# Attention with the values as the stationary operand, normalised before the value product, unrolled and skewed over three batches

**Profile.** How to read it: one execution, slowest core, us unless ns; L and a number is a source line. 1 busy time by engine, 2 the same in 40 slices (tenths; PEclk the granted TensorE clock), 3 DMA queues, 4 the chain that set the end, 5 groups by cost and what they waited for, 6 DMA issues and landing times.

```text
span 679.1 us, 13257 instructions
## 1 busy us (share of the span) xinstructions
PE 644.6 (95%) x4404; PEld 554.8 (82%) x4404; DVE 511.1 (75%) x1350; ACT 370.4 (55%) x676; POOL 258.3 (38%) x277
## 2 busy tenths in 40 slices
PE   1699999999999999999999999899999999999997
PEld 0468878788788798797897887888989989999996
DVE  4676887889888888888888897756798975564554
ACT  3366665655645655656557456445555445444442
POOL 2654957545546447356455454303110110110100
PEclk9899999999999999999999999969999999999999
DMA  8300000000000000000000000000000001000001
GB/s 311 96 1 28 2 28 27 1 27 27 0 27 3 24 27 0 27 27 0 27 27 0 0 0 0 1 1 1 1 1 1 0 32 63 32 14 17 31 22 41
DMA packets 15656, 16.90 MB, mean 25 GB/s; under 512 B 784, under 2 KB 14608, under 8 KB 15632
## 3 DMA queue, kind: packets, MB, share of 16 engines
q1 hardware_dynamic: 15344, 15.99, 7.1%
q10 hardware_dynamic: 288, 0.60, 0.3%
HBM read 12.40 MB, written 4.19 MB: 24 GB/s over the span
## 4 chain that ended last, share of the span: by engine, by line
PE 74%; DVE 8%; issue 6%; ACT 5%; POOL 2%; DVEq 0%; ACTq 0%; POOLq 0%
PE bank L264 21%; PE bank L486 15%; PE bank L470 14%; PE bank L363 10%; PE bank L351 4%; PE bank L330 2%; DVE qk L613 1%; PE bank L309 1%; DVE probT L635 1%; PE bank L378 1%; PE bank L459 1%; ACT prob L1023 1%; PE bank L320 1%; POOL w_lo L1239 1%; DVE cn L582 1%
## 5 line engine op out<-in xcount | busy, mean ns | idle before, releaser
L363 PEld LDWEIGHTS bank<-v_aug,probT 128*128 128x128 f32 x1024 | 126.2, 194 | 7.9 <-DVE probT L635 3.9
L363 PE MATMUL bank<-v_aug,probT 128*128 128x65 f32 x1024 | 130.3, 273 | 2.4 <-DVE probT L635 0.7
L1023 ACT ACTIVATE prob<-prob,mn 128x512 f32<-128x512 f32 x128 | 85.5, 715 | 37.7 <-DVE mn L628 37.7
L628 DVE CUSTOM_DVE_ANT_0 prob<-bank,maskb 128x512 f32<-128x512 f32 x128 | 83.2, 688 | 25.5 <-PE bank L264 24.2
L1113 ACT ACTIVATE prob<-bank,vecs_sb 128x512 f32<-128x512 f32 x72 | 49.5, 688 | 86.7 <-PE bank L470 86.2
L786 DVE TENSOR_TENSOR h_lo<-prob,h_hi 128x512 fp32r<-128x512 f32 x72 | 56.8, 789 | 48.6 <-ACT h_hi L1118 47.3
L1030 ACT COPY probT<-bank 128x512 f32<-128x512 f32 x64 | 37.3, 583 | 83.4 <-PE bank L351 83.3
L486 PE MATMUL bank<-w_hi,h_hi 128*128 128x256 f32 x288 | 82.1, 285 | 0.5 <-ACT h_hi L1118 0.5
L351 PE MATMUL bank<-vecs_sb,prob 128*128 128x128 f32 x512 | 80.7, 280 | 0.0
L486 PE MATMUL bank<-w_lo,h_hi 128*128 128x256 f32 x288 | 80.4, 279 | 0.0
L486 PE MATMUL bank<-w_hi,h_lo 128*128 128x256 f32 x288 | 80.3, 279 | 0.0
(11 more groups left out here) (162 smaller groups left out, 1519.5 us busy)
## 6 DMA issues: line engine op xcount, KB each, us to landing
x_all<-in_x SPq DMA_DIRECT2D x16, 256.0 KB, 2.8
out<-x_all SPq DMA_DIRECT2D x7, 512.0 KB, 2.9
c_in<-in_ctx_in SPq DMA_DIRECT2D x16, 192.0 KB, 2.7
x_all<-in_w SPq DMA_DIRECT2D x2, 1152.0 KB, 12.6
sq<-in_w_lat SPq DMA_DIRECT2D x1, 768.0 KB, 7.7
row_b<-in_rows ACTq DMA_DIRECT2D x1, 512.0 KB, 6.1
prob<-in_w_ctx SPq DMA_DIRECT2D x1, 512.0 KB, 8.4
mask_all<-in_mask SPq DMA_DIRECT2D x1, 512.0 KB, 9.2
```

Of the source, the lines that this page charges most:

```text
L363: last = pe.matmul(o_bank[:, h * (DH + 1):(h + 1) * (DH + 1)], probT[:, u % 4, k, :], v_aug[p][:, k, h, :], start=(k == 0), stop=(k == KT ...
L628: dve.tensor_tensor_reduce(prob[:, u, :], s_bank[u % 2][:, :], maskb[p][:, :], 1.0, BIG, ALU.add, ALU.min, mn[:, u:u + 1]).then_inc(s_mask ...
L1023: act.activation(prob[:, u, :], prob[:, u, :], ACT.Exp, bias=mn[:, u:u + 1], scale=-1.0).then_inc(p_ready, 1)
```

**Starting point.**

- time, median of 3 runs (lowest to highest): 678.22 us (676.1 to 678.7)
- the profiled execution: its time, its span: 680.84 us, 679.1 us
- PE busy over the span: 644.6 us (95%)
- DVE busy: 511.1 us (75%)
- ACT busy: 370.4 us (55%)
- POOL (GpSimd) busy: 258.3 us (38%)
- share of the chain that ended last: PE, DVE, issue, ACT: 74%, 8%, 6%, 5%
- DVE, attention stretch: copy of latent values from PSUM: 678 ns, once per batch
- DVE: division of an output tile, and its reciprocal: 424 ns and 177 ns, twice per batch
- DVE: doubled 64 columns of the normalised context: 305 ns, twice per batch
- ACT: keeping a copy of the residual: 621 ns, once per batch

**Task.**

```python
xn = layernorm(x, ln_x_g, ln_x_b)              # context
ln = layernorm(latents, ln_l_g, ln_l_b)
q = ln @ Wq.T
kv = concatenate([xn @ Wkv.T, ln @ Wlkv.T], axis=1)     # 512 keys
k, v = kv[..., :256], kv[..., 256:]
q, k, v = split_heads(q), split_heads(k), split_heads(v)
attn = einsum('bhid,bhjd->bhij', rmsnorm(q) * SCALE, rmsnorm(k))
attn = softmax(where(full_mask, attn, -max))
out = einsum('bhij,bhjd->bhid', attn, v)
return out.transpose(0, 2, 1, 3).reshape(b, m, 256) @ Wo.T + bo
```

**Patch.** The value product is turned round: a head's 64 value columns are the stationary operand (128x64) and 256 queries of `probT` move, so the output is already transposed; the two heads of a pair write to the two halves of the output's partitions, in alternating instructions. As the sum is then needed per column, the probabilities are divided before they are transposed: the exponential accumulates its sum (`den`), DVE takes the reciprocal, and GpSimd multiplies each of the eight 128x512 units. The transposes of the output, its division and the column of ones are gone. The copy of the latent values moves from DVE to ACT, the mask's bias from GpSimd to DVE, the residual is added in place, and the context's last 64 columns are loaded twice. All loops of the attention are unrolled; a step holds the attention of batch t, the rest of batch t-1 and the front of batches t+1 and t+2. Units are ordered by pair of heads. The third score pair, both value products of the batch before and the fourth score pair stand one after another.

```diff
-            def weighted_values(t, u, p):
-                qt, h = divmod(u, HEADS)
-                pe.wait_ge(pt_even if u % 2 == 0 else pt_odd, 4 * t + u // 2 + 2)
...
+            def weighted_values(t, c):
+                p = t % 2
+                pe.wait_ge(pt_even, 4 * t + 2 * c + 3)
+                pe.wait_ge(pt_odd, 4 * t + 2 * c + 3)
...
                 for k in range(KT):
-                    last = pe.matmul(o_bank[:, h * (DH + 1):(h + 1) * (DH + 1)], probT[:, u % 4, k, :],
-                                     v_aug[p][:, k, h, :], start=(k == 0), stop=(k == KT - 1))
+                    for odd in range(2):
+                        h = 2 * c + odd
+                        last = pe.matmul(o_bank[DH * odd:DH * odd + DH, c * N:(c + 1) * N],
+                                         v_tok[p][:, k, h * DH:(h + 1) * DH], probT[:, h, k, :],
+                                         start=(k == 0), stop=(k == KT - 1))
                 last.then_inc(pv_done, 1)
...
+            def step(t):
+                ctx_transposes(t + 1)
+                k_transposes(t, 0)
+                k_transposes(t, 1)
+                prob_transposes(t - 1, 1)
+                prob_transposes(t - 1, 2)
...
+                project_qk(t + 1, 0)
+                project_v(t + 1)
+                scores(t, 0)
+                prob_transposes(t - 1, 4)
+                project_qk(t + 1, 1)
+                scores(t, 2)
+                prob_transposes(t - 1, 3)
+                prob_transposes(t - 1, 6)
...
+                project_ctx(t + 1, 0)
+                prob_transposes(t - 1, 5)
+                project_ctx(t + 1, 1)
+                prob_transposes(t - 1, 7)
+                scores(t, 4)
+                weighted_values(t - 1, 1)
+                weighted_values(t - 1, 0)
+                scores(t, 6)
+                q_transposes(t + 1)
+                lat_transposes(t + 2)
...
+                out_projection(t - 1, kind_bank["y"])
+                prob_transposes(t, 0)
...
+            def inverse_sums(t, u0):
+                dve.wait_ge(e_done, 8 * t + u0 + 2)
+                dve.reciprocal(rden[:, u0:u0 + 2], den[:, u0:u0 + 2]).then_inc(rden_s, 1)
...
+            def exponentials(t, u):
+                act.wait_ge(s_masked, 8 * t + u + 3)
+                act.activation(prob[:, u, :], prob[:, u, :], ACT.Exp, bias=mn[:, u:u + 1], scale=-1.0,
+                               accum_out=den[:, u:u + 1]).then_inc(e_done, 1)
...
+            def scale_prob(t, u):
+                if u % 2 == 0:
+                    pool.wait_ge(rden_s, 4 * t + u // 2 + 1)
+                pool.tensor_scalar(prob[:, u, :], prob[:, u, :], rden[:, u:u + 1], 1.0, ALU.mult, ALU.mult
+                                   ).then_inc(p_ready, 1)
```

More of the change, by code:

```diff
@@ L93, in build @@
         mask_all = sb("mask_all", [P, B * N], U8)
-        c_in = [sb(f"c_in{p}", [P, TT, DC]) for p in range(2)]
+        c_in = [sb(f"c_in{p}", [P, TT, DC + DH]) for p in range(2)]
         st6 = sb("st6", [P, 4, 6])
@@ L112, in build @@
         rr = sb("rr", [P, 6 * HEADS])
-        v_aug = [sb(f"v_aug{p}", [P, KT, HEADS, DH + 1]) for p in range(2)]
+        v_tok = [sb(f"v_tok{p}", [P, KT, D]) for p in range(2)]
         maskb = [sb(f"maskb{p}", [P, KEYS]) for p in range(2)]
@@ L215, in build, with of_batch, run, load @@
         block = ctx.enter_context(nc.Block())
+        def of_batch(op):
+            def run(b, *args, **kwargs):
+                if 0 <= b < B:
+                    op(b, *args, **kwargs)
+            return run
         @block.sync
         def _(sp):
[L220 to L224, removed]
+            def load(b):
+                p = b % 2
+                if b > 1:
+                    sp.wait_ge(ln_ready, b - 1)
+                t = slice(TT * b, TT * (b + 1))
+                sp.dma_start(x_all[:, t, :], x_t[:, t, :]).then_inc(batch_in[p], 16)
+                sp.dma_start(c_in[p][:, :, 0:DC], c_t[:, t, :]).then_inc(batch_in[p], 16)
+                sp.dma_start(c_in[p][:, :, DC:DC + DH], c_t[:, t, P:DC]).then_inc(batch_in[p], 16)
+            load(0)
             sp.dma_start(wlat_raw, w_lat.rearrange("(k p) n -> p k n", p=P)).then_inc(wlat_in, 16)
             sp.dma_start(wctx_raw, w_ctx.rearrange("(k p) n -> p k n", p=P)).then_inc(wctx_in, 16)
-            load(1, 1)
+            load(1)
             sp.dma_start(mask_all[:, :], mask.rearrange("(o b) n -> o (b n)", o=1).broadcast_to([P, B * N])).then_inc(mask_in, 16)
@@ L231, in _ @@
             sp.dma_start(w2_raw, w2.rearrange("(k p) n -> p k n", p=P)).then_inc(w2_in, 16)
[L232 to L242, removed]
+            for b in range(2, B):
+                if b == (TILES - 2 * HT) // TT:
+                    sp.wait_ge(w_lo_s, 2)
+                if b == (TILES - HT) // TT:
+                    sp.wait_ge(w_lo_s, 6)
+                load(b)
             with sp.Fori(0, PAIRS - 1) as g:
@@ L266, in split_products, with lat_transposes @@
                 return last
-            def front_transposes(f, need_ln, need_c):
+            @of_batch
+            def lat_transposes(f):
                 pe.wait_ge(ln_ready, f + 1)
-                take("lnT", need_ln)
+                if f:
+                    pe.wait_ge(rd["v01"], f)
                 for kt in range(2):
@@ L275, in front_transposes, with ctx_transposes @@
                 last.then_inc(ps["lnT"], 1)
-                take("cT", need_c)
+            @of_batch
+            def ctx_transposes(f):
+                if f:
+                    pe.wait_ge(rd["kv0"], f)
                 for kt in range(2):
@@ L286, in lat_pairs, with project_qk, project_v @@
                         for kt in range(2)]
[L288 to L291, removed]
+            @of_batch
+            def project_qk(f, j):
+                if j == 0:
+                    pe.wait_ge(lnT_lo_ready, f + 1)
+                    pe.wait_ge(rd["cT"], f + 1)
+                elif f:
+                    pe.wait_ge(rd["kT1"], f)
                 split_products(kind_bank[f"qk{j}"][:, :], lat_pairs(j, 0, 2 * D)).then_inc(ps[f"qk{j}"], 1)
-            def project_v(f, need):
-                take("v01", need)
+            @of_batch
+            def project_v(f):
+                if f:
+                    pe.wait_ge(rd["kT0"], f)
                 for j in range(TT):
@@ L298, in project_v, with project_ctx @@
                 last.then_inc(ps["v01"], 1)
[L300 to L313, removed]
+            @of_batch
+            def project_ctx(f, j):
+                if j == 0:
+                    pe.wait_ge(cT_stacked, f + 1)
+                    pe.wait_ge(cT_lo_ready, f + 1)
+                pe.wait_ge(rd[f"qk{j}"], f + 1)
+                t = slice(j * P, (j + 1) * P)
+                dst = kind_bank[f"kv{j}"][:, :]
+                pe.matmul(dst, cT_hi[:, 1, t], wctx_hi[:, 1, :], start=True, stop=False)
+                pe.matmul(dst, cT_hi[:, 1, t], wctx_lo[:, 1, :], start=False, stop=False)
+                pe.matmul(dst, cT_hi[:, 0, t], wctx_hi[:, 0, :], start=False, stop=False)
+                pe.matmul(dst, cT_hi[:, 0, t], wctx_lo[:, 0, :], start=False, stop=False)
+                pe.matmul(dst, cT_lo[:, t], wctx_hi[:, 0, :], start=False, stop=True).then_inc(ps[f"kv{j}"], 1)
+            @of_batch
             def q_transposes(f):
                 pe.wait_ge(lat_scaled, f + 1)
-                take("qT", ("kv1", f + 1))
+                pe.wait_ge(rd["kv1"], f + 1)
                 for c in range(2):
@@ L322, in q_transposes, with k_transposes @@
                 last.then_inc(ps["qT"], 1)
-            def k_transposes(f, c, need):
-                if c == 0:
+            @of_batch
+            def k_transposes(f, c):
+                if c:
+                    pe.wait_ge(rd["qT"], f + 1)
+                else:
                     pe.wait_ge(ctx_scaled, f + 1)
-                take(f"kT{c}", need)
+                    if f + 1 < B:
+                        pe.wait_ge(rd["lnT"], f + 2)
+                    else:
+                        pe.wait_ge(rd["v01"], f + 1)
                 for t in range(KT):
@@ L526, in ffn @@
                     outputs(g, m, each=not more and m == HT - 1)
-            weighted_values(B - 1, 0, 1)
-            attend(B - 1, 1, range(2, 4))
-            for kt in range(2):
-                z_transposes(0, kt, first=True)
-            attend(B - 1, 1, range(4, 9))
+            def step(t):
[4 more added lines that the diff above has]
+                prob_transposes(t - 1, 2)
+                if t == -1:
+                    pe.wait_ge(wlat_lo_s, 1)
+                project_qk(t + 1, 0)
[6 more added lines that the diff above has]
+                prob_transposes(t - 1, 6)
+                if t == -1:
+                    pe.wait_ge(wctx_lo_s, 1)
+                project_ctx(t + 1, 0)
[8 more added lines that the diff above has]
+                lat_transposes(t + 2)
+                if t == 1:
+                    pe.wait_ge(wo_lo_s, 1)
```

(269 more changed lines are left out.)

383 lines of the change are left out of this document (103 added, 280 removed).

**Outcome.** Run time went down by 4.2%.

The changed kernel takes 649.71 us (median of 4 runs, 648.63 to 650.72) against 678.32 us before: a ratio of 0.9584, with a 95% interval of 0.9559 to 0.961. That is 28.6 us less, where 48 us less was forecast.

What follows compares the result with a forecast made beforehand. The prediction took TensorE to bound the attention: a batch falls from 26.6 to 23.4 us, sixteen gains of 3.2 us give 678 - 51 = 627 us, and a longer fill makes it 630 us, between 604 and 660 us.

Steps and rivals of the forecast that it cites:

- 3.5 us side by side and 7.0 us one after another: Attention's new value product on TensorE, per batch: 16 matmuls of two instructions each; side by side was expected.
- a price of 0.22 us for an fp32 instruction with 256 moving columns: TensorE in the value product: estimated from fp32 transposes of 128 columns at 0.11 us each.
- 3.5 us per batch off TensorE's path: TensorE in attention: 6.6 us of old value product plus 0.45 us of output transposes, less 3.5 us of new product.
- the 23.4 us for a batch: Attention batch: down from 26.6 us, a gain of 3.2 us, with TensorE at 23.1 us and three engines above 20 us.
- GpSimd's load: GpSimd per batch: 15.2 us before, 6 to 7 us more for eight multiplications of 512 columns, about 21 us.
- VectorE's: VectorE's load per batch: 22.6 us, less about 2.5 us, plus about 1.0 us for reciprocals and mask's bias, near 21 us.
- 16 batches of 3.2 us: Whole attention: sixteen batches save 51 us, taking 678 us to 627 us.
- a slightly longer fill: Start of the deeper pipeline: raises the forecast from 627 us to 630 us.
- The strongest way to the other side: Column halves do not overlap, GpSimd's multiplications take twice as long, delaying transposes: 27.5 us per batch, 693 us; slower: 0.10.

**Why the prediction held, and where it was off.**

**The main cause of the gain is that the two heads of a pair run side by side in the two halves of TensorE's columns.** The value product of a batch fell from 6.9 us to 3.61 us. With the same instructions, sizes and order but both heads in one half, it took 7.02 us and the kernel 700.16 us (one run) instead of 650. The prediction had 3.5 us side by side and 7.0 us one after another, from a price of 0.22 us for an fp32 instruction with 256 moving columns; the trace shows 216 ns. Side by side is 7.02 / 3.61 = 1.94 times as fast. The Trainium skill's page "TensorE: Matmul & The Clock Gate" states in its Part 3, on packing small matmuls, that a matmul with fewer than 128 output rows leaves part of the array idle, and that several such matmuls run concurrently when each has its own tiles of it. The trace agrees for two halves of the columns.

**TensorE's work fell further than was said.** The prediction took 3.5 us per batch off TensorE's path: 3.1 us of the value product and the 0.45 us of the output's transposes. In a full batch its busy time fell by 26.5 - 22.1 = 4.4 us. A small part of the difference lies in the value product: the prediction took eight units at 0.83 us, 6.6 us, but the last two stand together and take 222.89 - 221.06 = 1.83 us, so the eight took 6.86 us. The larger part, 0.7 us, lies in the score pairs, which stopped briefly in the old order; such stops do not count as idle. The timeline of PE of the kernel before:

```profile
203.54 0.80 PE L264 MATMUL bank<-zT_hi,h_hi 64*128 64x512 f32 x2
...
204.74 0.66 PE L351 MATMUL bank<-vecs_sb,prob 128*128 128x128 f32 x4
205.45 0.50 PE L264 MATMUL bank<-zT_hi,h_hi 64*128 64x512 f32 x1
...
206.06 0.49 PE L264 MATMUL bank<-zT_hi,h_hi 64*128 64x512 f32 x1
...
206.96 0.50 PE L309 MATMUL bank<-wctx_hi,cT_hi 128*128 128x512 f32 x1
...
221.06 2.00 PE L363 MATMUL bank<-v_aug,probT 128*128 128x65 f32 x16
222.89 0.61 PE L320 MATMUL bank<-vecs_sb,qk 128*128 128x128 f32 x4
```

The score pair at 205.45 us has its second head 0.61 us behind the first and takes 1.51 us; the pair at 203.54 us takes 1.20 us; the batch's other two take 0.90 and 0.91 us. After the change the four pairs of the batch from 209.00 us take 0.90, 0.91, 1.07 and 0.97 us, without the waits behind the last: 3.85 us in place of 4.52. The two heads of the pair at 205.45 us each start 0.06 us behind the end of one of VectorE's maskings, whose last instructions are these:

```profile
205.31 0.08 DVE L628 DVE_READ_ACCUMULATOR2_ANT mn<- 128x1 f32 x1
205.92 0.08 DVE L628 DVE_READ_ACCUMULATOR2_ANT mn<- 128x1 f32 x1
```

So the old order ran into VectorE there. No run tried this by itself.

**The step that missed is the 23.4 us for a batch: it put TensorE's work at 23.1 us and left 0.3 us for its waits.** A full batch takes 24.1 us, of which 22.1 us are work and 2.0 us are waits (0.2 us before). That the sum came out only 0.7 us short is in part luck: 1.0 us too much work stood against 1.7 us too little waiting. The waits come from a buffer that is freed late and from a queue that is served in order. The value product stands late in the step, in the run with the last score pairs. ScalarE needs the buffer that it reads for the next batch's values, so its copies start only then, and the query transposes and the output projection wait for the end of them. With a third buffer for the values the kernel took 633.76 us, 16 us less. Behind that wait a second one was hidden: GpSimd's new multiplications stand in its queue ahead of the scaling of the keys. Without them alone, which leaves the output undivided and so is a probe and no usable kernel, it took 644.13 us; without both waits 614.66 us and 21.8 us per batch, with TensorE busy for 29.83 of 30 us. The forecast had named GpSimd's load (about 21 us per batch, measured 241.65 / 12 = 20.1 us) and VectorE's (near 21 us, measured 251.10 / 12 = 20.9 us), and both sizes held; what it left out is that an engine with idle time left can still be late with the one small operation on which TensorE waits. Leaving the multiplications out takes away GpSimd's load and the place in its queue at once; whether scaling the keys ahead of them would do as much was not tried.

**The pipeline's end was mis-sized.** The prediction counted 16 batches of 3.2 us, 51 us, and gave 3 us to a slightly longer fill. A full batch gained 26.67 - 24.13 = 2.54 us, which is 40.6 us in sixteen, and the two profiled spans differ by 31.1 us; so 9.5 us went at the ends, where 3 us were allowed. The fill took 0.4 us more. The drain took 8.5 us more (35.44 against 26.94 us from the last batch's first scores to its output projection), because the deeper skew leaves the batch before last with transposes, value products and an output projection still to do there. TensorE was not busy for 6.6 us of it, against 2.4 us before. The granted clock of the two stretches, 0.86 after and 0.81 before, does not account for the longer one. This is read from the two traces alone.

**The strongest way to the other side was priced too low and did not happen.** The forecast put a kernel without the overlap, and with multiplications of twice the length, at 693 us; without the overlap alone it already takes 700 us. The multiplications took 865 ns each, eight of them 6.9 us per batch, within the forecast 6 to 7 us.

Two things stay open: what it is worth by itself that score pairs and value products stand one after another in a single run on TensorE, and what the shorter drain of a shallower skew would be worth. No run tried either.

**What to carry to other kernels.**

Price a turned-round product by its moving columns and by whether its halves are in different column groups: here that was the difference between 3.6 and 7.0 us per batch, between a gain of 4% and a loss of 3%. When a skewed order moves a product to the end of a step, ask which buffer it frees and who waits for it: two buffers can be enough for a right result and still hold up the next batch's copies until the very end of the step. And read an in-order queue by the position of the small operations that others wait for. One wait can hide another: removing the first alone gave 16 us and the second alone 6 us, and both together 35 us.

**What the runs showed of the hardware.**

- With one head's eight instructions ahead of the other's in the program, TensorE still ran 12 pairs of them side by side: the product took 4.60 us and not 7.0 us. The pairs begin after four instructions of a head have run alone. The trace does not name the head of a record; but with both heads in one half no two starts were less than 215 ns apart, so the second of a pair 5 ns behind the first is taken to be the other head's. It then started ahead of instructions that stand before it in the program.
- ScalarE's exponential with an accumulated sum has a second instruction that reads the sum, at 216 ns; eight per batch are 1.7 us. VectorE's read of the value that its masking accumulates takes 84 ns. What ScalarE's reads cost the kernel was not tried; ScalarE was busy for 198.02 of 289.59 us.
- An fp32 instruction of the value product takes 0.10 us with 65 moving columns (and 128 stationary ones) and 216 ns with 256 (and 64 stationary ones): four times the moving columns cost twice the time.
